# Mixture of experts at the end of a transformer kernel: still down weights, streaming tokens, and a product that spreads the router weights

### What is the reference?

```python
logits = jnp.einsum('sbd,de->sbe', x, gate_w) + gate_b
top_w, top_idx = jax.lax.top_k(logits, 2)
probs = jax.nn.softmax(top_w, axis=-1)
comb = jnp.sum(jax.nn.one_hot(top_idx, 8) * probs[..., None], axis=-2)
out = jnp.zeros_like(x)
for e in range(8):
    h = jax.nn.relu(jnp.einsum('sbd,df->sbf', x, w1[e]) + b1[e])
    y = jnp.einsum('sbf,fd->sbd', h, w2[e]) + b2[e]
    out = out + comb[..., e:e + 1] * y
...
x = x + jnp.tanh(g_ffn[1]) * out      # x inside is layer-normalised
```

### What does the change do?

The down products swap their sides: the weights stand still, and 400 tokens of the hidden layer stream. Their output has features on the partitions, so the router weight of a token no longer lies on a partition. A float32 product of a selecting matrix `pick` (built by GpSimd) with the turned router weights puts it on all partitions, for each expert. The blocks of one expert's down products alternate with those of the next expert's up products. The router on VectorE is mixed with the first expert's low parts, and the biases are the start of the sum. Behind the last expert the sum is turned back, added to `x` and stored in two halves; the separate phase for the store is gone. All loops over experts are written out, in place of hardware loops.

```diff
 @block.tensor
+                def up_products(e, f):
+                    u = e % 2
+                    if f == 0:
+                        pe.wait_ge(sem("expert_up_split"), e + 1)
+                    pe.wait_ge(sem("expert_hidden_free"), FT * e + f + 1)
+                    for k, (left, right) in enumerate(((up_high, x_high), (up_low, x_high), (up_high, x_low))):
...
+                        for c in range(2):
+                            ins = nc.tensor.matmul(ps[:, 2 * (f % 2) + c, 0:HALF], left[:, u, D * f:D * f + D],
+                                                   right[:, c * HALF:(c + 1) * HALF], start=(k == 0), stop=(k == 2))
+                    ins.then_inc(sem("expert_hidden_psum"), 1)
+                def down_products(e, f):
+                    u = e % 2
+                    if f == 0:
+                        pe.wait_ge(sem("expert_down_split"), e + 1)
+                        pe.wait_ge(sem("expert_out_free"), e + 1)
+                    pe.wait_ge(sem("expert_hidden_split"), FT * e + f + 1)
+                    for k, (left, right) in enumerate(((down_high, hidden_high), (down_low, hidden_high),
+                                                       (down_high, hidden_low))):
+                        for c in range(2):
+                            ins = nc.tensor.matmul(ps[:, 4 + c, 0:HALF], left[:, u, f, :],
+                                                   right[:, f, c * HALF:(c + 1) * HALF],
+                                                   start=(f == 0 and k == 0), stop=(f == FT - 1 and k == 2))
+                    if f == FT - 1:
+                        ins.then_inc(sem("expert_out_psum"), 1)
...
+                def router_weight(e):
+                    pe.wait_ge(sem("expert_weight_spread"), e)
+                    for c in range(2):
+                        ins = nc.tensor.matmul(ps[:, 6 + c, 0:HALF], pick[:, e, :], combT[:, c * HALF:(c + 1) * HALF],
+                                               start=True, stop=True)
+                    ins.then_inc(sem("router_weight_psum"), 1)
...
+                for f in range(FT):
+                    up_products(0, f)
+                    if f == 0:
...
+                for e in range(NE):
+                    for f in range(FT):
+                        down_products(e, f)
+                        if e + 1 < NE:
+                            up_products(e + 1, f)
+                        if e == 0 and f == 0:
+                            pe.wait_ge(sem("router_weights_ready"), 1)
...
+                        if e == 0 and f == 1:
+                            pe.wait_ge(sem("router_weightsT_ready"), 1)
...
+                        if e == 0 and f == 2:
+                            pe.wait_ge(sem("expert_total_ready"), 1)
+                            router_weight(0)
+                        if e and f == 0:
+                            router_weight(e)
...
 @block.scalar
+                def hidden_layers(e, f):
+                    act.wait_ge(sem("expert_hidden_psum"), FT * e + f + 1)
+                    if e:
+                        if f < FT - 1:
+                            act.wait_ge(sem("expert_down_done"), (FT - 1) * (e - 1) + f + 1)
+                        else:
+                            act.wait_ge(sem("expert_out_psum"), e)
...
 @block.vector
+                def combine(e, c, w):
+                    o = HALF * c
+                    dve.wait_ge(sem("expert_out_psum"), e + 1)
+                    dve.wait_ge(sem("expert_weight_spread"), e + 1)
+                    nc.vector.tensor_tensor(halves(part[:, o:o + w], HALF), ps[:, 4 + c:4 + c + w // HALF, 0:HALF],
+                                            halves(spread_weight[:, o:o + w], HALF), ALU.mult
+                                            ).then_inc(sem("expert_out_free"), 1)
+                    dve.wait_ge(sem("expert_out_free"), e + 2 + c)
+                    nc.vector.tensor_tensor(total[:, o:o + w], total[:, o:o + w], part[:, o:o + w], ALU.add
+                                            ).then_inc(sem("expert_added"), 1)
+                    dve.wait_ge(sem("expert_added"), e + 1 + c)
+                for e in range(NE - 1):
+                    if e == 0:
+                        weight_spread(0)
+                    for f in range(FT - 1):
+                        low_hidden(e + 1, f)
+                        if e and f == 0:
+                            weight_spread(e)
+                    combine(e, 0, NTOK)
+                    low_hidden(e + 1, FT - 1)
+                weight_spread(NE - 1)
+                for c in range(2):
+                    combine(NE - 1, c, HALF)
+                for c in range(2):
+                    dve.wait_ge(sem("expert_turned"), c + 1)
+                    mine = core.x[:, NB // 2 * c:NB // 2 * (c + 1), :].rearrange("s b d -> s (b d)")
+                    nc.vector.scalar_tensor_tensor(out=mine, in0=ps[0:S, c, :], scalar=core.gates[0:S, 3:4], in1=mine,
+                                                   op0=ALU.mult, op1=ALU.add).then_inc(sem("out_ready"), 1)
 @block.sync
+                for c in range(2):
+                    sp.wait_ge(sem("out_ready"), c + 1)
+                    sp.dma_start(core.out[NB // 2 * c:NB // 2 * (c + 1), :, :].rearrange("b s d -> s b d"),
+                                 core.x[:, NB // 2 * c:NB // 2 * (c + 1), :]).then_inc(sem("out_stored"), 16)
```

More of the change, by code:

```diff
@@ L1468, in project_tensor @@
     transpose_x(core, pe, core.xn, 6).then_inc(sem("xT_psum"), 1)
[L1469 to L1478, removed]
 def project_vector(core, dve):
@@ L1539, in experts_phase, with load_up, load_down @@
         combT = sb("router_weightsT", [NE, NTOK])
[L1540 to L1550, removed]
+        pick = sb("router_pick", [NE, NE, D])
+        spread_weight = sb("router_weight_spread", [D, NTOK])
+        part = sb("expert_part", [D, NTOK])
+        total = sb("expert_total", [D, NTOK])
+        def load_up(sp, e, u):
+            sp.dma_start(up[:, u, :], dram["L1_ffn_w1"][e, :, :]).then_inc(sem(f"expert_weights_loaded{u}"), 16)
+        def load_down(sp, e, u):
+            sp.dma_start(down[:, u, :, :], dram["L1_ffn_w2"][e, :, :].rearrange("(f p) d -> p f d", p=D)
+                         ).then_inc(sem(f"expert_weights_loaded{u}"), 16)
         with nc.Block() as block:
@@ L1559, in _ @@
                 for e in range(2):
-                    load_expert(sp, e, e)
+                    load_up(sp, e, e)
+                    load_down(sp, e, e)
                 sp.dma_start(up_bias[:, :, :], dram["L1_ffn_b1"].rearrange("e (f p) -> p e f", p=D),
                              allow_slow_non_contiguous=True).then_inc(sem("expert_bias_loaded"), 16)
[L1563 to L1566, removed]
+                for e in range(2, NE):
+                    sp.wait_ge(sem("expert_up_split"), e - 1)
+                    sp.wait_ge(sem("expert_down_split"), e - 1)
+                    load_up(sp, e, e % 2)
+                    load_down(sp, e, e % 2)
+                for c in range(2):
+                    sp.wait_ge(sem("out_ready"), c + 1)
+                    sp.dma_start(core.out[NB // 2 * c:NB // 2 * (c + 1), :, :].rearrange("b s d -> s b d"),
+                                 core.x[:, NB // 2 * c:NB // 2 * (c + 1), :]).then_inc(sem("out_stored"), 16)
+                sp.wait_ge(sem("out_stored"), 32)
             @block.gpsimd
@@ L1575, in _ @@
                                    ).then_inc(sem("router_lower_ready"), 1)
[L1576 to L1587, removed]
+                pool.wait_ge(sem("router_lower_ready"), 2)
@@ new lines, in _ @@
+                pool.memset(pick[:, :, :], 0.0).then_inc(sem("router_pick_ready"), 1)
+                pool.wait_ge(sem("router_pick_ready"), 1)
+                pool.affine_select(out=pick[:, :, :], in_=pick[:, :, :], compare_op=ALU.not_equal, fill=1.0, base=0,
+                                   pattern=[[-1, NE], [0, D]], channel_multiplier=1
+                                   ).then_inc(sem("router_pick_ready"), 1)
+                pool.wait_ge(sem("router_pick_ready"), 2)
+                for e in range(NE):
+                    u = e % 2
+                    pool.wait_ge(sem(f"expert_weights_loaded{u}"), 32 * (e // 2) + 32)
+                    if e >= 2:
+                        pool.wait_ge(sem("expert_hidden_psum"), FT * (e - 1))
+                    pool.tensor_copy(up_high[:, u, :], up[:, u, :]).then_inc(sem("expert_highs"), 1)
+                    pool.wait_ge(sem("expert_highs"), 2 * e + 1)
+                    pool.tensor_tensor(up_low[:, u, :], up[:, u, :], up_high[:, u, :], ALU.subtract
+                                       ).then_inc(sem("expert_up_split"), 1)
+                    if e >= 2:
+                        pool.wait_ge(sem("expert_out_psum"), e - 1)
+                    pool.tensor_copy(down_high[:, u, :, :], down[:, u, :, :]).then_inc(sem("expert_highs"), 1)
+                    pool.wait_ge(sem("expert_highs"), 2 * e + 2)
```

(132 more changed lines are left out.)

### What does the profiler show before the change?

How to read it: one execution, slowest core, us unless ns; L and a number is a source line. 1 busy time by engine, 2 the same in 40 slices (tenths; PEclk the granted TensorE clock), 3 DMA queues, 4 the chain that set the end, 5 groups by cost and what they waited for, 6 DMA issues and landing times. The chain is left out here.

```text
span 1489.4 us, 27963 instructions
## 1 busy us (share of the span) xinstructions
PE 1258.4 (84%) x10046; PEld 823.3 (55%) x10046; DVE 1019.9 (68%) x2142; ACT 700.9 (47%) x906; POOL 509.4 (34%) x313
## 2 busy tenths in 40 slices
PE   4995799889899755589989899898989989996897
PEld 2553255545455444345656666565656656666665
DVE  3604776545567244669869696897958889879675
ACT  2021155655556522126655655555555655740464
POOL 2000701111100010025555554565554565861151
PEclk9656699999999977569989999999999999988799
DMA  6000222221111021010000101001010100001010
GB/s 106 1 3 5 63 52 51 52 49 30 27 32 32 2 53 29 0 25 1 11 15 1 25 1 26 1 2 24 1 26 1 25 1 2 1 24 35 15 42 11
DMA packets 66224, 33.63 MB, mean 23 GB/s; under 512 B 28506, under 2 KB 61746, under 8 KB 66098
## 3 DMA queue, kind: packets, MB, share of 16 engines
q1 hardware_dynamic: 64490, 31.30, 10.0%
q10 hardware_dynamic: 1608, 0.62, 0.2%
HBM read 21.78 MB, written 0.41 MB: 15 GB/s over the span
## 5 line engine op out<-in xcount | busy, mean ns | idle before, releaser
L1203 POOL TENSOR_TENSOR x_sums<-x_sums,x_probs 120x800 f32<-120x800 f32 (+1 forms) x176 | 362.4, 2059 | 204.2 <-ACT x_probs L1351 199.5
L1351 ACT ACTIVATE x_probs<-psum,x_boost 120x800 f32<-120x800 f32 (+1 forms) x192 | 177.9, 927 | 270.4 <-PE psum L1288 245.6
L1433 DVE TENSOR_TENSOR x_probs_low<-x_probs,x_probs_high 120x800 f16<-120x800 f32 (+1 forms) x192 | 280.4, 1465 | 22.1 <-ACT x_probs_high L1357 11.9
L1404 DVE CUSTOM_DVE_ANT_0 x_junk<-psum,x_masked 100x480 f16<-100x480 f32 (+1 forms) x384 | 243.4, 656 | 24.9 <-PE psum L1229 15.6
L860 ACT ACTIVATE x_probs<-psum 120x800 f32<-120x800 f32 (+1 forms) x192 | 160.8, 837 | 123.9 <-PE psum L786 116.9
L903 DVE TENSOR_REDUCE x_max<-psum 128x1 f32<-128x480 f32 (+1 forms) x312 | 182.2, 652 | 31.8 <-PE psum L746 27.7
L1357 ACT ACTIVATE x_probs_high<-x_probs 120x800 f16<-120x800 f32 (+1 forms) x192 | 167.1, 870 | 6.5
L1229 PE MATMUL psum<-x_context_high,x_queries_high 128*100 128x480 f16 (+1 forms) x384 | 152.9, 406 | 15.1 <-DVE x_max L1404 10.2
L1259 PE MATMUL psum<-x_probs_high,x_values_high 120*128 120x400 f16 (+1 forms) x384 | 131.6, 343 | 32.5 <-DVE x_probs_low L1433 32.2
L1259 PE MATMUL psum<-x_probs_high,x_values_low 120*128 120x400 f16 (+1 forms) x384 | 130.9, 341 | 0.0
L1259 PE MATMUL psum<-x_probs_low,x_values_high 120*128 120x400 f16 (+1 forms) x384 | 130.9, 341 | 0.0
(11 more groups left out here) (233 smaller groups left out, 2010.8 us busy)
## 6 DMA issues: line engine op xcount, KB each, us to landing
context<-in_ctx SPq DMA_DIRECT2D x16, 480.0 KB
x_keys<-x_keys_high SPq DMA_DIRECT2D x64, 90.2 KB, 2.1
context<-in_ctx SPq DMA_DIRECT2D x16, 242.0 KB
x_keys<-x_keys_low SPq DMA_DIRECT2D x32, 90.2 KB, 2.1
expert_up<-in_L_ffn_w SPq DMA_DIRECT2D x9, 256.0 KB, 2.8
expert_down<-in_L_ffn_w SPq DMA_DIRECT2D x9, 256.0 KB, 3.1
x_mask_raw<-in_mask_BxSxS_bf SPq DMA_DIRECT2D x8, 141.0 KB
raw_Wq<-in_L_xattn_Wq SPq DMA_DIRECT2D x1, 512.0 KB, 4.7
```

The source lines that it names most:

```text
L1203: ins = pool.tensor_tensor(dst, dst, src, ALU.add)
L1351: nc.scalar.activation(halves(probs[0:r, s % RING, :], HALF), ps[0:r, 2 * (s % 2):2 * (s % 2) + 2, 0:HALF], ACT.Exp, bias=boost[0:r, 0:1], ...
L1404: nc.vector.tensor_tensor_reduce(junk[:, p % 2, 0:w], bank[0:S, 0:w], masked[0:S, u, o:o + w], 1.0, -3.0e38, ALU.add, ALU.max, mx[:, a, c: ...
L1433: nc.vector.tensor_tensor(plow[0:r, s % HALF_RING, :], probs[0:r, s % RING, :], phigh[0:r, s % HALF_RING, :], ALU.subtract).then_inc(sem(" ...
```

### How long did it take before?

| | |
|---|---|
| time, median of 3 runs | 1492.23 us |
| profiled execution: its own time | 1491.12 us |
| profiled execution: its span | 1489.4 us |
| busy over the span: TensorE, VectorE, ScalarE, GpSimd | 84%, 68%, 47%, 34% |
| busy from 1403 to 1479 us (76 us, in the experts): TensorE, VectorE, ScalarE, GpSimd | 70.73, 52.70, 48.00, 31.36 us |
| granted clock there, share of full | 1.00 |
| granted clock from 1371 to 1395 us and from 1395 to 1403 us | 0.57, 0.64 |

### Did it help?

The edit cost 1.5% of the run time.

The kernel after the change takes 1516.79 us (median of 4 runs, 1515.37 to 1521.84), beside 1494.44 us for the kernel before (4 runs, 1485.97 to 1504.78). The ratio is 1.0152, with a 95% interval of 1.0083 to 1.0222: slower, by about 22 us, and above the range of 1481 to 1509 us; whether by more than 2% is open, as the interval reaches over it. The profiled execution took 1516.7 us, its span is 1515.0 us.

What follows compares the result with a forecast made beforehand. No engine is full in the expert phase: TensorE's 9.8 us of work plus a 2.1 us stand make periods of 11.9. Experts end 10 us later, the tail saves about 4: 6 slower, 1498 us, range 1481 to 1509.

Steps and rivals of the forecast that it cites:

- A wait behind the third low part, of 2.1 us: Each expert: VectorE combines behind the next expert's third low part, so banks free 4.2 us after up products; TensorE stands 2.1.
- Every term priced at full clock: Expert phase: durations were taken or scaled from the kernel before's trace, giving a period of 11.9 us, 1.15 longer.
- The terms of work: TensorE in one expert: 8.2 us of up and down products plus 1.56 for two router-weight products, making 9.8 us.
- The start and the tail: First expert ends near 1408 us instead of 1403.1, TensorE still waiting for the router; behind the experts, about 4 us less.
- The way to the other side: Expert phase: combination slips ahead of that low part, or spread products are cheaper; period 9.8 us, total 1482 us.

### Why was the prediction wrong?

The prediction said 1498 us, with a range of 1481 to 1509; the kernel took 1516.79. It had the side right (slower) and the place; its wait was sized too small, and the fall of the clock was not in it at all.

**The main cause.** VectorE combined an expert's output only behind the low part of the next expert's third hidden block, so the output banks came free late and TensorE stood idle for 2.74 us in five of seven experts; behind four of these five stands it ran at about half clock. With these two calls swapped on VectorE and nothing else changed, the stand was 0.12 us from the second on, the period (from one expert's first down product to the next expert's) fell from 14.30 to 10.03 us, and the kernel took 1494.36 us, level with the kernel before (0.996, interval 0.9913 to 1.0006). From VectorE's last addition of the attention to the end this gave back 22.8 of the 25.4 us that the change had cost there.

**A wait behind the third low part, of 2.1 us: right in its mechanism, mis-sized.** The prediction let TensorE stand for 2.1 us in each expert, priced with a low part of 1.0 to 1.44 us. Undisturbed, the stand is 1.86 us: so it was when GpSimd's split was held back, and so it is in the changed kernel's last stand, where GpSimd has nothing left to split. In the five before it the low part took 1.88 us instead of 0.99, more than the longest that the prediction had. The change waits for the end of the down products in two places, on GpSimd before it splits the next down weights and on VectorE before it combines, and so the split falls right beside this low part. Holding the split back until the multiply was done took 0.88 us off the stand. The first stand was the longest, 4.04 us: there VectorE first waits to copy the spread weights, behind the router (1407.96 us), and three low parts of the second expert (4.16 us) follow before it combines. Over the seven stands of the changed kernel (4.04, five of 2.74 and 1.86 us, together 19.6) the prediction had 14.7: 4.9 us of the miss. The Trainium skill, in the section "Who interferes with whom" of "SBUF — State Buffer", says that a VectorE instruction with both inputs in SBUF contends with a GpSimd instruction that reads SBUF, and that one with at most one SBUF input doesn't, outside VectorE's two-port modes. The traces agree: the low part, with two, went from 0.99 to 1.88 us, and the multiply, with one in PSUM, took 0.98 to 0.99 us with GpSimd at work or without.

**Every term priced at full clock: the step that failed.** The kernel before ran its experts at a granted clock of 1.00, and the prediction took its durations from there without asking whether a longer stand would keep it. It did not. Behind four of the five stands of 2.74 us without any product the granted clock was 0.54 to 0.60, which is the lower level, 1.2 GHz, for most of the stretch:

```profile
1414.00:1426.00 12.00, 11.97 (x31) 5.00 (x32) 4.56 (x4) 2.50 (x3) 0.73 (x1) 0.50 0.11 36
1432.90:1436.40 3.50, 3.50 (x13) 1.49 (x13) 2.53 (x2) 0.00 (x0) 0.69 (x1) 0.60 0.37 118
1447.20:1451.00 3.80, 3.80 (x13) 1.62 (x13) 2.53 (x2) 0.00 (x0) 0.70 (x1) 0.55 0.33 108
1461.50:1464.90 3.40, 3.36 (x12) 1.51 (x12) 2.58 (x2) 0.00 (x0) 0.75 (x1) 0.58 0.36 111
1475.60:1479.00 3.40, 3.40 (x16) 1.71 (x16) 2.51 (x2) 1.17 (x2) 0.67 (x1) 1.00 0.00 0
1488.20:1491.90 3.70, 3.66 (x12) 1.61 (x12) 1.96 (x2) 0.00 (x0) 0.00 (x0) 0.54 0.00 0
```

(The view by stretch of the changed kernel: the first row lies behind the stand of 4.04 us, the others behind the five of 2.74 us; behind the fourth of these, at 1475.60, the clock did not fall.) A period with a stand of 2.74 us and full clock is 12.66 us, and one with the last stand of 1.86 us is 11.78. The six periods took 18.86, 14.30, 14.35, 14.04, 12.66 and 13.45 us, together 87.7, where five of 12.66 and one of 11.78 are 75.1: 12.6 us is an estimate of the price of the half clock, and the largest part of the 18.5 us by which the seven experts (98.8 us) exceeded the forecast (80.3 us). With 14 products of no use put into each stand, the period was 12.67 us, the clock 1.00 behind every stand, and the kernel at 1509.99 us; its six periods took 12.0 us less than the changed kernel's. So the clock falls because TensorE has nothing to do, and not because of the mix. The Trainium skill, in the section "HAM oscillation — how this bites in real kernels" of "TensorE: Matmul & The Clock Gate", describes a kernel that waits for DMA between short bursts of products and starts each burst at the lower clock. The traces agree in kind, with waits for VectorE in place of DMA, and not for every stand: of the rows above, one stayed at 1.00.

**The terms of work.** Six products of 400 columns take 1.01 us in both halves of the mix, as forecast. The float32 products that spread the router weight took 1.54 us in an expert, forecast 1.56. They eat what the new shape gives: 24 down products at 1.01 us for six make 4.0 us, where the 96 of before made about 5.7 (72 in 4.26 us). With those products cut from 400 to 8 columns, beside the swapped order, the period fell by 1.0 us to 9.04. What the mix could gain was small from the start, since TensorE was busy for 70.03 of the 75.3 us of the seven experts before: with the swapped order the period is 10.03 us, beside 10.75 before.

**The start and the tail.** The end of the first expert's down products was forecast at 1408 us and came at 1408.8, 5.5 us later in its stretch than before. TensorE still waits for the router's weights in the middle of the first expert, and VectorE has them 26.8 us behind the start of its last addition of the attention (L1761 ends at 1398.02), where it had them after 20.9 us before (L1703, at 1392.02): low parts and the router's later product now come in between. The clock doesn't explain it, as its mean over the stretch rose from 0.59 to 0.67. The tail was forecast 4 us shorter and was 3.6 shorter (11.0 to 7.4 us).

**The way to the other side.** The prediction named a combination ahead of that low part as the way to 1482 us. Its sum for this left out the 5 us that it had itself put on the start. Made so, the kernel took 1494.36 us: the period was the forecast one, within 0.3 us, but the first stand of 2.18 us and the half clock behind it stayed (its second expert took 15.0 us, 1416.34 to 1431.34), and so did the longer start. With the products that spread the router weight cut to 8 columns as well the kernel took 1490.9 us.

### What carries over to other kernels?

When work of two iterations is interleaved on the busiest engine, place the operation that frees its output buffer by when that engine will want the buffer, and not by when the last input of the iteration comes; here one swapped call was worth 22.8 us. Price a new stand of TensorE twice, for its length and for the half clock that may follow it, and take no duration from a stretch at full clock without asking what that stretch did to keep it. A helper engine that is woken by the same event as the critical operation collides with it; one more wait on the helper was worth 15.1 us here, most of it by the clock.

### What did the runs show of the hardware?

The clock's answer to a stand is not regular: behind stands of 1.86 us it stayed at 1.00 in every period (58.9 us of such periods in the run with the split held back), behind the five of 2.74 us in the changed kernel it fell four times and stayed once, and the first stand of 2.18 us in the run with the swapped order was followed by 11.6 us at 0.56. Fourteen products of 0.17 us, whose output nobody reads, kept it at 1.00 where the changed kernel had 0.86 over the seven experts.

The chain of waits can name the wrong engine: it led from TensorE's stand to GpSimd's split with 1.84 us of "issue" between them, in which VectorE ended the low part and ran the multiply. The semaphores in the program and the timeline (the multiply ends at 1447.10, the product starts at 1447.19) told it.
